# First attention: key groups made two slots later, in two pieces, and the loads ahead of the first batch reordered

### What does this kernel compute?

```python
x = x + jnp.tanh(g_xattn[0]) * _L0_xattn_ref(_layernorm(x, axis=-1), ctx_1024, L0_xattn_Wq, ...)
x = x + jnp.tanh(g_ffn[0]) * _L0_ffn_ref(_layernorm(x, axis=-1), L0_ffn_Wg, L0_ffn_W1, L0_ffn_W2)
...
```

### Which lines change?

In the steady part: group g is made in slot 6g - 8 instead of 6g - 10 (the group of slot 0 stays there); GpSimd does the first two operations of the split in that slot and the last two in the next one, behind that slot's query split; SyncE issues both halves of a group's DMAs in the same iteration, one before and one behind the queries' DMAs, where the second half had come an iteration later. The scaled output biases are made in slot 12 instead of 6.

Ahead of the first batch: the zeros of key slot 1 are written by VectorE before its first statistics instead of by GpSimd; ScalarE makes the first queries before it issues its half of key group 0; the second load of x holds two more batches; the other key slot's constant rows, the rest of the context and four of five output biases are loaded later.

```diff
-KEYS_AT = {max(0, 6 * g - 10): g for g in range(1, KGROUPS)}
+KEYS_AT = {max(0, 6 * g - 8): g for g in range(1, KGROUPS)}
...
-X_PARTS = ((0, 2), (2, 8), (8, 16), (16, 24), (24, 32))
+X_PARTS = ((0, 2), (2, 10), (10, 16), (16, 24), (24, 32))
...
             e.tensor_tensor(rest, whole, part(0), ALU.subtract).then_inc(l0k["krest"], 1)
+
+        def end_of_keys(e, g):
...
             l0k.wait(e, "krest", 0, g + 1)
             e.tensor_copy(part(1), rest).then_inc(l0k["k1"], 1)
...
             load("l0x", *LOADS["l0x"])
+            load("ctx", *LOADS["ctx"])
             shift_rows(0)
-            load("ctx", *LOADS["ctx"])
             keys_in(0, 0)
             queries_in(0)
-            load("gb", *LOADS["gb"])
+            part_of_x(2)
+            load("gb", LOADS["gb"][0])
             queries_in(1)
-            shift_rows(1)
-            part_of_x(2)
             queries_in(2)
-            load("ctx2", *LOADS["ctx2"])
-            for s in range(LEAD, STEPS_ALL + LEAD):
+            for s in range(LEAD, STEPS_ALL):
                 b = 2 * (s - LEAD)
+                if b % KGROUP == 0 and KSLOTS <= b // KGROUP + 1 < KGROUPS:
+                    keys_in(b // KGROUP + 1, 0)
                 if s == LEAD + 1:
+                    keys_in(1, 0)
                     keys_in(1, 1)
-                for half in range(2):
-                    if (b - 2 * half) % KGROUP == 0 and KSLOTS <= (b - 2 * half) // KGROUP + 1 < KGROUPS:
-                        keys_in((b - 2 * half) // KGROUP + 1, half)
-                if is_pair(s):
-                    queries_in(s)
+                queries_in(s)
+                if b % KGROUP == 0 and KSLOTS <= b // KGROUP + 1 < KGROUPS:
+                    keys_in(b // KGROUP + 1, 1)
                 if s == LEAD:
-                    keys_in(1, 0)
+                    shift_rows(1)
+                    load("ctx2", *LOADS["ctx2"])
+                if s == LEAD + 2:
+                    load("gb", *LOADS["gb"][1:])
...
             keys(0)
             tokens(0)
+            queries(0)
             e.wait_ge(s_vinit, 1)
             half_keys_in(e, 0, 1)
-            queries(0)
...
+            e.memset(zeros_of_keys(1), 0.0).then_inc(s_const, 1)
             front_stats(0)
...
             rest_of_keys(e, 0)
+            end_of_keys(e, 0)
...
             front_rstd(0)
-            e.memset(zeros_of_keys(1), 0.0).then_inc(s_vinit, 1)
             front_rstd(1)
-            e.memset(vblk0.rearrange("p u h c -> p (u h c)"), 0.0).then_inc(s_vinit, 1)
             split_queries(0)
...
                 if b in KEYS_AT:
                     rest_of_keys(e, KEYS_AT[b])
-                if b == 6:
+                if b - 1 in KEYS_AT:
+                    end_of_keys(e, KEYS_AT[b - 1])
+                if b == 12:
                     gated_biases()
```

More of the change, by code:

```diff
@@ L88 @@
 VSLOTS = 3
-SPARE = (("k", 0), ("v", 0), ("k", 1), ("v", 1), ("k", 2), ("v", 2), ("k", 3), ("v", 3), ("v", 4), ("k", 4), ("v", 5), ("k", 5), ("v", 6), ("v", 7))
-KEYS_AT = {max(0, 6 * g - 10): g for g in range(1, KGROUPS)}
+SPARE = (("k", 0), ("v", 0), ("k", 1), ("v", 1), ("k", 2), ("v", 2), ("v", 3), ("k", 3), ("v", 4), ("k", 4), ("v", 5), ("v", 6), ("k", 5), ("v", 7))
+KEYS_AT = {max(0, 6 * g - 8): g for g in range(1, KGROUPS)}
 VALUES_AT = {4 * v - 3: v for v in range(1, NB // VGROUP)}
@@ L490, in rest_of_keys @@
             e.tensor_tensor(rest, whole, part(0), ALU.subtract).then_inc(l0k["krest"], 1)
+        def end_of_keys(e, g):
+            b0, b1 = key_group(g)
+            n = (b1 - b0) * NT
+            rest = krest[:, 0:n]
+            part = lambda k: kparts[:, k, 0:n]
             l0k.wait(e, "krest", 0, g + 1)
@@ L564, in build @@
             "l0x": [(w0q[:, 2, :], A["w0x"][:, 2]), (eye16[:, :].bitcast(U16), A["c_eye16"]), (bv0[:, :], rows("bv0", P))],
-            "gb": [(gb[:, :, :].rearrange("p a b -> p (a b)"), rows("obias", P)), (gb2[:, :], rows("obias2", P))],
+            "gb": [(gb[:, 0, :], A["obias"][0:D].partition_broadcast(P)),
+                   (gb[:, 1:5, :].rearrange("p a b -> p (a b)"), A["obias"][D:5 * D].partition_broadcast(P)), (gb2[:, :], rows("obias2", P))],
             "l0f": [(w1_0[:, n:n + 2], A["w1_0"][n:n + 2].rearrange("e d f -> d e f")) for n in range(0, NE, 2)]
@@ L758, in keys_in @@
                 if g < KSLOTS:
-                    e.wait_ge(s_vinit, g + 1)
+                    e.wait_ge((s_vinit, s_const)[g], (1, 6)[g])
                 else:
@@ L2858, in gated_biases @@
                 biases.n = 1
+                e.wait_ge(s_w["gb"], 16 * len(LOADS["gb"]))
                 biases(e.tensor_tensor(gb[:, 2, :], gb[:, 2, :], gb2[:, :], ALU.add))
@@ L2871, in _ @@
             e.memset(zeros_of_keys(0), 0.0).then_inc(s_vinit, 1)
+            e.memset(vblk0.rearrange("p u h c -> p (u h c)"), 0.0).then_inc(s_vinit, 1)
             e.wait_ge(s_const, 5)
             front_rstd(0)
-            e.memset(zeros_of_keys(1), 0.0).then_inc(s_vinit, 1)
             front_rstd(1)
-            e.memset(vblk0.rearrange("p u h c -> p (u h c)"), 0.0).then_inc(s_vinit, 1)
             split_queries(0)
@@ L2879, in _ @@
             split_queries(1)
-            e.wait_ge(s_vinit, 3)
+            e.wait_ge(s_vinit, 2)
             for j in range(2):
@@ L2885, in _ @@
             e.wait_ge(s_tanh, 1)
-            e.wait_ge(s_w["gb"], 16 * len(LOADS["gb"]))
+            e.wait_ge(s_w["gb"], 16)
             e.tensor_scalar(gbx[:, 0:D], gb[:, 0, :], tg[:, 0:1], None, ALU.mult).then_inc(s_gb, 1)
             e.wait_ge(s_gb, 1)
-            e.wait_ge(s_vinit, 5)
+            e.wait_ge(s_vinit, 4)
             def slot(b, s, u):
```

### Where does the old version spend its time?

The page is one execution under the profiler, slowest core; times in us unless marked ns, Lnnn a source line. Parts: engine busy times, 40 slices in busy tenths (PEclk is TensorE's granted clock), DMA queues, the critical chain, the costliest instruction groups (busy, mean ns, idle before and its releaser), DMA issues.

```text
span 670.7 us, 12663 instructions; the slowest of 8 cores (655.0 to 670.7 us)
## 1 busy us (share of the span) xinstructions
PE 584.8 (87%) x4545; PEld 468.0 (70%) x4545; DVE 374.2 (56%) x1163; ACT 280.2 (42%) x656; POOL 207.7 (31%) x343
## 2 busy tenths in 40 slices
PE   3895968989895787899899977999999999789998
PEld 2564756767673576785799965676777777479897
DVE  5574847778884864349622243655555464683311
ACT  2272646757774343356511231323223112455443
POOL 6546635655632110001910022446001124340000
PEclk9895987979998795979955887999998799699999
DMA  7642522232310162371000034000000000000000
GB/s 159 152 134 74 124 76 75 78 88 76 87 37 15 54 204 64 103 229 32 1 1 0 1 131 120 1 1 0 1 1 1 8 4 0 1 1 0 1 10 8
DMA packets 44007, 36.17 MB, mean 54 GB/s; under 512 B 7805, under 2 KB 38213, under 8 KB 43818
## 3 DMA queue, kind: packets, MB, share of 16 engines
q1 hardware_dynamic: 42938, 34.81, 18.9%
q10 hardware_dynamic: 1008, 0.56, 0.3%
HBM read 24.85 MB, written 0.26 MB: 37 GB/s over the span
## 4 chain that ended last, share of the span: by engine, by line
PE 51%; DVE 7%; ACT 3%; DMA 3%; issue 2%; POOL 1%; DVEq 0%; ACTq 0%; POOLq 0%
PE ps L1258 48%; PE ps L1262 3%; DMA arena<-bfly_dn_dram 2%; DMA arena<-bfly_up_dram 1%; DVE xl L2494 1%; ACT arena L880 1%; DVE arena L2333 1%; DVE arena L2441 1%; ACT arena L851 0%; ACT arena L1045 0%; DVE st L2324 0%; POOL arena L2976 0%; DVE nmx L2128 0%; DVE smx L2123 0%; POOL rstd L2924 0%
## 5 line engine op out<-in xcount | busy, mean ns | idle before, releaser
L1258 PE MATMUL ps<-arena 77*32 77x128 f32 (+12 forms) x3568 | 437.4, 304 | 30.3 <-issue 6.2
L1258 PEld LDWEIGHTS ps<-arena 128*128 128x128 f32 (+7 forms) x3568 | 348.0, 161 | 95.6 <-issue 40.0
L851 ACT ACTIVATE arena<-ps 128x256 f32<-128x256 f32 (+5 forms) x185 | 63.7, 367 | 71.8 <-PE ps L1262 35.7
L929 ACT ACTIVATE arena<-ps 77x512 f32<-77x512 f32 x128 | 75.2, 592 | 43.8 <-PE ps L1258 42.3
L1262 PE MATMUL ps<-eye,arena 128*128 128x128 f32 (+1 forms) x298 | 59.6, 307 | 24.9 <-issue 7.4
L1262 PEld LDWEIGHTS ps<-eye,arena 128*128 128x128 f32 (+1 forms) x298 | 38.0, 155 | 47.0 <-issue 30.3
L2206 DVE TENSOR_REDUCE smx<-ps 128x6 f32<-128x462 f32 (+1 forms) x96 | 52.3, 573 | 7.0 <-PE ps L1258 6.3
L456 POOL TENSOR_TENSOR veps<-mv,eps 128x2 f32<-128x2 f32 (+1 forms) x12 | 2.7, 227 | 128.7 <-DVE mv L444 128.7
L1239 ACT ACTIVATE arena<-ps,b 128x256 f32<-128x256 f32 x64 | 26.9, 471 | 25.4 <-PE ps L1258 25.0
L2600 DVE TENSOR_TENSOR arena<-ps,arena 128x384 f32<-128x384 f32 x24 | 13.4, 558 | 35.7 <-PE ps L1258 35.7
L1140 ACT ACTIVATE arena<-ps 128x336 f32<-128x336 f32 (+1 forms) x40 | 12.3, 351 | 41.6 <-PE ps L1262 41.6
(11 more groups left out here) (288 smaller groups left out, 744.3 us busy)
## 6 DMA issues: line engine op xcount, KB each, us to landing
arena<-arena SPq DMA_DIRECT2D x96, 64.0 KB, 2.1
arena<-arena SPq DMA_DIRECT2D x54, 57.8 KB
arena<-w_dram SPq DMA_DIRECT2D x8, 256.0 KB, 3.2
arena<-w_dram SPq DMA_DIRECT2D x1, 2048.0 KB, 9.7
arena<-bfly_up_dram SPq DMA_DIRECT2D x7, 256.0 KB, 3.2
arena<-bfly_dn_dram SPq DMA_DIRECT2D x7, 256.0 KB, 2.8
xl<-x_dram SPq DMA_DIRECT2D x3, 512.0 KB, 4.6
arena<-wkv_dram SPq DMA_DIRECT2D x1, 1024.0 KB, 8.0
```

Source lines behind the costliest of these rows:

```text
L851: e.activation(out_, in_, ACT.Copy).then_inc(s[name], 1)
L929: e.activation(PT0[0:NT, b % 2, 4 * k:4 * k + 4, :].rearrange("p h q -> p (h q)"), ps[0:NT, st_bank(b, k), :], ACT.Exp, scale=HD ** -0.5). ...
L1258: return e.matmul(o_, lhsT, rhs, start=start, stop=stop)
```

### How fast was the old version?

| what | value |
|---|---|
| time, median of 3 (lowest to highest) | 671.88 us (671.02 to 672.67) |
| the profiled execution's time | 672.46 us |
| its span on core 0, the slowest | 670.7 us |
| spans of the 8 cores | 655.0 to 670.7 us |
| busy share of the span: TensorE, VectorE, ScalarE, GpSimd | 87%, 56%, 42%, 31% |
| core 0, 49 to 62 us: TensorE busy, granted clock | 5.29 us of 13, 0.67 |
| core 0, 82 to 102 us: TensorE busy, granted clock | 13.25 us of 20, 0.81 |
| core 0, 142 to 162 us: TensorE busy, granted clock | 19.03 us of 20, 1.00 |

### What did the forecast say?

The prediction took TensorE to bound the first attention, with all gain from waiting and clock. Its terms, 2 + 3 + 9 + 5 = 19 us, took 672 to 653 us, range 643 to 664 with 8 chances in 10.

### Did it help?

The kernel now needs 1.2% less time.

The changed kernel takes 664.01 us (median of 11 runs, 660.51 the lowest) beside 672.67 us for the kernel before, run on the same chips. The ratio is 0.9879, 95% interval 0.9838 to 0.992: faster by 1.2%, about 8 us, where 19 us were forecast. Runs in which the cores of a whole die were slowed stay out of every ratio here, but not out of the medians. The ratios are the safer numbers, since the median of the kernel before itself was 675.95 and 676.07 us beside the experiments.

A forecast was written before the change was run, and what follows sets the result against it.

The forecast's parts named there:

- the sum of 19 us: Whole kernel: 2 us ahead of the first batch, 3 and 9 at the two borders, 5 for small waits; 672 to 653 us.
- The bound: First attention: TensorE bounds it while operands come in time; at key-group borders they don't, as GpSimd waits for DMAs.
- The half clock as part of the price: After TensorE runs dry at a border, its clock stays at 0.50 for some 14 us of full work.
- Second border, 9 us: From the second border on, GpSimd's wait and TensorE's own lack of keys should vanish: 9 us there, part of it clock.
- Ahead of the first batch, 2 us: ScalarE's queries go first; SyncE's queue gives back half, VectorE pays a clearing of 3696 columns: 2 us net gain.
- First border, 3 us: Key DMAs still follow a query transfer, so TensorE still waits; only GpSimd's part goes, 3 us.
- The two small waits, 5 us: GpSimd's two small DMA waits, 6.5 us together, mostly covered by queued work: 5 us gained with their clock.
- The feared case: Keys made two slots later reach TensorE too late at every border: five new 3 us stalls, ending near 680 us.

### Why was the prediction right on where the gain comes from and wrong on its size?

**The main cause of the measured outcome.** Two opposite effects. Making the keys two slots later and issuing their second half earlier ended the time in which GpSimd stood waiting for key DMAs with value copies and query splits behind it; these two parts alone, with all loads as before, take the kernel to 652.3 us, ratio 0.9688 (0.9616 to 0.976), and the attention ends 18.0 us sooner. The same change moved a load of 462 KB and one of 770 KB to a place directly ahead of the twelve DMAs of the first refilled key group; these land later, TensorE waits for them (5.0 us on core 0) and then works at half clock for some 7 us. With just these two loads back in their old place the changed kernel took 656.1 us, ratio 0.9705 (0.963 to 0.978), beside 0.9879 with them moved, and its attention ended 17.4 us sooner than before instead of 10.0.

**The step that failed.** At the first border the forecast had the twelve key DMAs still follow a query transfer. They follow the moved loads, for which the sum of 19 us had no term: it put them at nothing, and the two of 462 and 770 KB cost 7.4 us of attention. That is most of the 9 us by which the forecast was too high; the rest lies in the terms below.

- **The bound.** Forecast: TensorE bounds the first attention, and loses time at key borders (where it turns to the next group of keys) because GpSimd waits for DMAs. Right: with only the making of keys moved the waits of 11.0 us and 16.3 us were gone and the ratio was 0.9818. Issuing the second half earlier, alone, gave 0.9872.
- **The half clock as part of the price.** Forecast: a dry TensorE costs the wait and then its clock. Right, and it shows on both sides: in the changed kernel the granted clock is at or near 0.50 from 52 to 62 us on core 0, while with the two loads put back it is 1.00 from 42 to 60 us. The forecast's reading that the clock stays low for some 14 us of full work was too strong: in the kernel before, TensorE was busy for 9.4 us of the 14 from 94 to 108 us, in which its clock was at or near 0.50.
- **Second border, 9 us: the most mis-sized of the four terms.** Measured 4.2 us (batch 10 to 16, 41.3 to 37.1 us). What failed here is the statement that TensorE's own lack of keys should vanish. GpSimd's wait vanished, TensorE's did not: on core 0 it waits 2.2 us and its clock falls for the next two windows, as the rows below show. With the two loads put back the term was 5.1 us, with later making and earlier issue alone 7.1 us, so the moved loads are not the main reason here.
- **Ahead of the first batch, 2 us: nothing came of it.** Measured -0.2 us at batch 0 and -0.9 us at batch 4; with the two loads put back -0.2 and -0.1 us, which is nothing that shows beside the spread of the cores. On core 0 ScalarE makes the first queries at 12.26 us instead of 15.76 us, but its six DMA issues now stand between them and the next token copy, which starts at 17.04 us against 17.38 before (rows of the changed kernel below). The forecast took an earlier start of one instruction on an in-order engine for an earlier finish of the chain. The chain went on through the very next computation of that engine.
- **First border, 3 us: near the measured number by luck.** Measured 2.6 us (batch 4 to 10). The forecast took the time of the key transfers as given and only GpSimd's part as gained. But later making and earlier issue alone gained 7.0 us here (40.2 to 33.2 us), and the changed kernel with its two loads put back 8.4 us (to 31.8 us); the moved loads took 5.8 us of these away again.
- **The two small waits, 5 us.** Measured 4.1 us from batch 16 to 31. Right within a microsecond; with later making and earlier issue alone it is 4.0 us.
- **The sum.** 2 + 3 + 9 + 5 = 19 us became -0.9 + 2.6 + 4.2 + 4.1 = 10.0 us at the end of the attention and 8 us in the time. That the last three, 17 us as forecast, come near the 18.0 us of later making and earlier issue alone is luck too: the borders measured 7.0 and 7.1 us there, not 3 and 9. The feared case, keys made too late at every border, did not come: beyond the second border the pace is better, not worse.

ScalarE of core 0 of the changed kernel ahead of the first batch (timeline):

```profile
12.26 0.48 ACT L864 ACTIVATE arena<-ps,b 128x256 f32<-128x256 f32 x1 [1.31 <-PE ps L1268]
...
13.57 3.30 ACTq L471 DMA_DIRECT2D arena<-arena  x5
...
17.04 0.37 ACT L861 ACTIVATE arena<-ps 128x256 f32<-128x256 f32 x1
```

The rows of the second border. SyncE's timeline, then TensorE's, then windows, all of core 0 of the changed kernel:

```profile
68.54 1.06 SPq L745 DMA_DIRECT2D gb<-obias_dram  x2
69.64 1.49 SPq L745 DMA_DIRECT2D before<-before_dram  x1
...
76.36 3.95 SPq L471 DMA_DIRECT2D arena<-arena  x6
80.42 3.78 SPq L778 DMA_DIRECT2D arena<-arena  x6
84.29 3.93 SPq L471 DMA_DIRECT2D arena<-arena  x6
```

```profile
91.01 0.53 PEld L1268 LDWEIGHTS ps<-arena 96*128 96x128 bf16 x8 [2.29 <-issue]
91.04 0.70 PE L1268 MATMUL ps<-arena 96*128 96x154 bf16 x8 [2.17 <-issue]
```

```profile
90.00:92.00 2.00, 0.96 (x21) 1.00 0.46 154
92.00:94.00 2.00, 2.00 (x18) 0.64 0.25 40
94.00:96.00 2.00, 2.00 (x24) 0.51 0.41 102
```

Fourteen loads for later use, issued from 68.54 to 76.26 us, stand ahead of the first half of the keys (twelve of them stood there in the kernel before too); that half, the queries and the second half then take SyncE 11.9 us to issue, until 88.22 us, and TensorE, which had run out of work near 88.9 us, goes on at 91.04 us. That those loads are what holds the keys up is argued from this order; a kernel with them behind the keys was not run.

The larger error was thus one of attention: the diff moved loads of over a megabyte, and the sum had no term for what stands behind them in the same queue.

### What carries over to other kernels?

When an in-order engine waits for a transfer, look at what stands behind the wait rather than at the wait itself, and move the wait to where the transfer has landed; here that alone was worth 12.5 us of attention, and 18 us together with the earlier issue of the second half, with no work removed. Then read the whole queue of DMA issues in time order: every load moved needs a price for what comes right behind it, in landing time and not only in issue time. On an engine that both computes and issues DMAs, putting one computation ahead of the issues gained nothing here, since the next link of the same chain stood behind them.

### What did the runs show of the hardware?

- Loads delay small transfers issued behind them by the same engine. With 462 and 770 KB issued ahead of twelve DMAs of 57.8 KB, the matmuls that need these began 4.7 us after the last issue, with neither 1.7 us, with the 770 KB alone 3.6 us, with the 462 KB alone 2.9 us (means of the cores that wait). Issue to landing on core 0 was 4.9 us for the smaller load (to 32 rows) and 6.3 us for the larger (to 128 rows), each with the other one put back; over all cores 4.9 to 7.3 and 4.7 to 7.4 us.
- VectorE operations took far longer beside a GpSimd clearing. Before, the two normalizations of the first pair took 3.51 us, from 5.76 to 9.27 us, while GpSimd cleared 3696 columns from 5.93 to 9.12 us; after, with nothing of the kind on GpSimd, they took 0.60 us. Rows of before, then of after (timeline, core 0):

```profile
5.76 3.51 DVE L450 TENSOR_SCALAR arena<-xl,f_mv,f_rs 128x128 f32<-128x128 f32 x2 [1.17 <-POOL f_rs L458]
```

```profile
7.07 0.60 DVE L450 TENSOR_SCALAR arena<-xl,f_mv,f_rs 128x128 f32<-128x128 f32 x2 [1.17 <-POOL f_rs L458]
```

  It brought nothing here, since TensorE's next step waited for another weight until 9.84 us. A clearing of GpSimd that ran beside one of VectorE from 2.20 to 3.92 us was not slowed by it: it took 3.18 us, and 3.19 us with none beside it. The Trainium skill's "SBUF — State Buffer", section "Who interferes with whom", says that VectorE in a two-port mode, which its tensor_scalar can enter, and a GpSimd operation exclude each other for a whole instruction; the 3.51 us agree with that, though no row shows which mode the operation ran in.
- A wait of TensorE of 5.0 us was followed by some 7 us of work at half clock, one of 2.2 us by about 3.4 us (from the clocks 0.64 and 0.51 of two windows of 2 us), on the same core of the changed kernel.
